# Landmark attention: the sums of the key features move from GpSimd to TensorE

**Profiler page.** How to read it: one execution, slowest core, us unless ns; L and a number is a source line. 1 busy time by engine, 2 the same in 40 slices (tenths; PEclk the granted TensorE clock), 3 DMA queues, 4 the chain that set the end, 5 groups by cost and what they waited for, 6 DMA issues and landing times. The chain is left out here.

```text
span 2740.2 us, 37674 instructions
## 1 busy us (share of the span) xinstructions
PE 2396.3 (87%) x13418; PEld 1032.8 (38%) x13418; DVE 1976.9 (72%) x4137; ACT 1440.3 (53%) x2836; POOL 385.9 (14%) x439
## 2 busy tenths in 40 slices
PE   5745699999999999999999999983889897766798
PEld 3422233333333343333333333322444444544455
DVE  3315599999988888998889888502555555999676
ACT  1322356666777777777777777770112113544454
POOL 3241000000000001100000000010111111343342
PEclk9876799999999999999999999995999998888799
DMA  3543200000300000400000000002011000000001
GB/s 97 183 161 96 87 11 20 4 8 11 87 11 11 11 11 30 112 15 11 11 11 11 5 5 5 5 12 89 27 29 40 25 21 1 1 1 1 1 24 39
DMA packets 93530, 91.70 MB, mean 33 GB/s; under 512 B 10400, under 2 KB 80816, under 8 KB 93360
## 3 DMA queue, kind: packets, MB, share of 16 engines
q1 hardware_dynamic: 93360, 89.48, 10.6%
HBM read 55.37 MB, written 33.82 MB: 33 GB/s over the span
## 5 line engine op out<-in xcount | busy, mean ns | idle before, releaser
L718 DVE TENSOR_REDUCE mx<-ps 128x1 f32<-128x512 f32 (+3 forms) x2304 | 1307.0, 638 | 230.7 <-PE ps L651 131.4
L700 ACT ACTIVATE pb<-ps 128x512 f32<-128x512 f32 (+3 forms) x2304 | 1087.3, 589 | 552.2 <-PE ps L669 550.3
L669 PE MATMUL ps<-qb,kb 98*128 98x512 bf16 (+3 forms) x2304 | 803.9, 367 | 48.4 <-DMA qb<-cr 36.0
L648 PE MATMUL ps<-kb,qb 96*128 96x512 bf16 (+3 forms) x2304 | 791.4, 369 | 49.3 <-POOL kb L739 39.7
L684 PE MATMUL ps<-pb,vb 128*32 128x512 f32 (+2 forms) x4608 | 516.3, 566 | 1.1 <-POOL pb L745 1.1
L669 PEld LDWEIGHTS ps<-qb,kb 98*128 98x128 bf16 x2304 | 218.0, 97 | 437.2 <-ACT pb L700 225.5
L648 PEld LDWEIGHTS ps<-kb,qb 96*128 96x128 bf16 x2304 | 220.4, 98 | 388.2 <-DVE mx L718 215.0
L745 POOL TENSOR_SCALAR_AFFINE_SELECT pb<-pb 128x512 f32<-128x512 f32 x128 | 81.3, 635 | 1551.0 <-ACT pb L700 1550.8
L875 PE MATMUL ps<-w_e,xt_c 128*128 128x512 f32 x512 | 239.8, 617 | 21.9 <-ACT xt_c L989 21.9
L684 PEld LDWEIGHTS ps<-pb,vb 128*32 128x32 f32 x4608 | 120.7, 109 | 232.3 <-issue 133.2
L1348 DVE SCALAR_TENSOR_TENSOR w_inv<-col_inv,sc_inv,w_inv 128x64 f32<-128x64 f32 x512 | 152.7, 371 | 2.3
(11 more groups left out here) (253 smaller groups left out, 1894.4 us busy)
## 6 DMA issues: line engine op xcount, KB each, us to landing
kb<-k_parts SPq DMA_DIRECT2D x192, 64.0 KB, 2.7
qb<-q_parts SPq DMA_DIRECT2D x192, 64.0 KB, 2.4
v_ones<-v_a SPq DMA_DIRECT2D x8, 1024.0 KB, 6.5
vb<-v_ones SPq DMA_DIRECT2D x32, 256.0 KB, 3.3
attn_sums<-ob SPq DMA_DIRECT2D x32, 256.0 KB, 2.1
q_parts<-part SPq DMA_DIRECT2D x24, 256.0 KB, 2.6
k_parts<-part SPq DMA_DIRECT2D x24, 256.0 KB, 4.6
x_a<-in_L_attn_x SPq DMA_DIRECT2D x8, 512.0 KB, 4.4
```

Source lines behind the costliest of these rows:

```text
L648: mm = pe.matmul(ps[:, bank, 0:wide], qb[0:KROWS, n % QSLOTS, j, s * P:(s + 1) * P], kb[g % 2][0:KROWS, j, b * T:b * T + wide], start=True ...
L669: pe.matmul(ps[:, u % SSLOTS, o:T], kb[g % 2][0:SROWS, j, c * P:(c + 1) * P], qb[0:SROWS, n % QSLOTS, j, o:T], start=True, stop=True).then ...
L700: act.activation(pb[:, q % PSLOTS, j, o:T], ps[:, u % SSLOTS, o:T], ACT.Exp).then_inc(sem["probs"], 1)
L718: dve.tensor_reduce(mx[:, n % 2, j, s, b:b + 1], ps[:, bank, 0:wide], AX, ALU.max).then_inc(sem["max_used"], 1)
```

**Timings so far.**

| what | before |
|---|---|
| median of 3 runs | 2743.26 us (2740.97 to 2751.27) |
| the profiled execution: its time, its span | 2742.2 us, 2740.2 us |
| busy TensorE (PE) | 2396.3 us, 87% of the span |
| busy VectorE (DVE) | 1976.9 us, 72% |
| busy ScalarE (ACT) | 1440.3 us, 53% |
| busy GpSimd (POOL) | 385.9 us, 14% |
| granted TensorE clock, share of full speed, mean | 0.936 |

**Computes.**

```python
landmarks = K[:, :, landmark_idx, :]
Phi_Q = jnp.exp(-_sq_dists(Q, landmarks) / temperature)      # per head: 4096 x 64
Phi_K = jnp.exp(-_sq_dists(K, landmarks) / temperature)
W_kernel = jnp.exp(-W_sq / temperature) + REG * jnp.eye(64)
Z = jnp.einsum('bhnk,bhnd->bhkd', Phi_K, V)
Y = jnp.linalg.solve(W_kernel, Z)
out_unnorm = jnp.einsum('bhnk,bhkd->bhnd', Phi_Q, Y)
Phi_K_sum = jnp.sum(Phi_K, axis=-2)[..., None]               # sum over the 4096 keys
norm = jnp.maximum(jnp.einsum('bhnk,bhko->bhno', Phi_Q, jnp.linalg.solve(W_kernel, Phi_K_sum)), 1e-10)
out = (out_unnorm / norm).transpose(0, 2, 1, 3).reshape(b, n, 256) @ Wo.T + bo
```

**Modification.** TensorE adds the key features up: behind the products of each 128 tokens it runs four matmuls with a 128 x 32 tile of ones as the stationary operand, into the second half of the bank ZP. GpSimd no longer keeps `acc`; its additions of `bo` go to the query part, one ahead of each tile's clamps. The eight matmuls that summed `acc` over the partitions are replaced by two more transposes.

```diff
-        acc = sb("acc", [P, H * M])
+        zero = sb("zero", [P, T])
-        zt = sb("zt", [P, 2, P])
+        zt = sb("zt", [P, 4, P])
@@ TensorE, products(i, s)
+                    for j in range(4):
+                        mm = pe.matmul(ps[32 * j:32 * j + 32, ZP, 2 * P:4 * P], k.ones[:, :], phk[s][:, 2 * j * P:2 * (j + 1) * P],
+                                       start=False, stop=True, tile_position=(0, 32 * j), skip_group_check=True)
                     mm.then_inc(sem["z_ps"], 1)
@@ TensorE, after the sweeps
-                pe.wait_ge(sem["acc"], SUB * NT)
-                for r in range(PAIRS):
-                    mm = pe.matmul(ps[:, PV, 2 * P + r:2 * P + r + 1], acc[:, r * P:(r + 1) * P], k.ones[:, :], start=True, stop=True)
                 pe.wait_ge(sem["zt"], 1)
-                for c in range(2):
+                for c in range(4):
                     tr = pe.transpose(ps[:, PV, c * P:(c + 1) * P], zt[:, c, :], k.ident[:, :])
@@ VectorE
                 def add_attention(i):
-                    if i == 0:
-                        dve.wait_ge(qsem["bo"], NT)
+                    dve.wait_ge(qsem["bo"], i + 1)
...
-                dve.tensor_copy(zt[:].rearrange("p c m -> p (c m)"), ps[:, ZP, 0:2 * P]).then_inc(sem["zt"], 1)
+                dve.tensor_copy(zt[:].rearrange("p c m -> p (c m)"), ps[:, ZP, :]).then_inc(sem["zt"], 1)
...
-                ch.step(dve.tensor_copy(z[:, :, DH:], bc(ps[:, PV, 2 * P:2 * P + PAIRS], 2, [P, PAIRS, 2])))
+                sums = ps[:, PV, 2 * P:4 * P].rearrange("p (e j x) -> p j e x", e=2, j=4)[:, :, :, 0]
+                ch.link(dve.tensor_copy(z[:, :, DH:].rearrange("p (j e) n -> p j e n", e=2), bc(sums, 3, [P, 4, 2, 2])))
@@ ScalarE, features(i, s)
                         act.wait_ge(sem["z_ps"], n - SUB + 1)
-                        act.wait_ge(sem["acc"], n - SUB + 1)
@@ GpSimd
-                for i in range(NT):
-                    for s in range(SUB):
-                        pool.wait_ge(sem["phi"], SUB * i + s + 1)
-                        pool.tensor_tensor(acc[:], acc[:], phk[s], ALU.add).then_inc(sem["acc"], 1)
-                        pool.wait_ge(sem["acc"], SUB * i + s + 1)
-                    xb = k.x2[:, i * SUB:(i + 1) * SUB, :]
-                    pool.tensor_tensor(xb, xb, bc(k.bo1[:, :], 1, [P, SUB, D]), ALU.add).then_inc(qsem["bo"], 1)
-                    pool.wait_ge(qsem["bo"], i + 1)
                 for i in range(NT + 1):
                     if i < NT:
+                        xb = k.x2[:, i * SUB:(i + 1) * SUB, :]
+                        if i == 0:
+                            pool.wait_ge(sem["inv"], 2)
+                        pool.tensor_tensor(xb, xb, bc(k.bo1[:, :], 1, [P, SUB, D]), ALU.add).then_inc(qsem["bo"], 1)
+                        pool.wait_ge(qsem["bo"], i + 1)
                         for r in range(PAIRS):
                             pool.wait_ge(qsem["exp"], PAIRS * i + r + 1)
@@ the constant
-        k.neghalf, k.ones = sb("neghalf", [P, SUB]), sb("ones", [P, 1])
+        k.neghalf, k.ones = sb("neghalf", [P, SUB]), sb("ones", [P, 2 * DH])
```

More of the change, by code:

```diff
@@ L1038, in nystrom @@
     names = ["ones", "lk", "wl", "l_ps", "w_ps", "n_ps", "rows_ps", "bias_ps", "la_sq", "la", "relu", "w_in", "dve",
-             "k_ps", "k_in", "kn_ps", "kn_in", "v_ps", "v_in", "c_ps", "clamp", "phi", "z_ps", "acc", "zero",
+             "k_ps", "k_in", "kn_ps", "kn_in", "v_ps", "v_in", "c_ps", "clamp", "phi", "z_ps", "zero",
              "row", "piv", "inv", "t_ps", "t_in", "zt", "zt_ps", "z", "y_ps", "y"]
@@ L1256, in _ @@
                 pe.wait_ge(sem["zero"], 1)
-                pe.matmul(ps[:, ZP, :], acc[:, 0:P], acc[:, 0:T], start=True, stop=True)
+                pe.matmul(ps[:, ZP, :], zero[:, 0:P], zero[:, :], start=True, stop=True)
                 for i in range(NT):
@@ L1435, in _ @@
                 dve.wait_ge(sem["zt_ps"], 1)
-                ch.step(dve.tensor_copy(z[:, :, DH:], bc(ps[:, PV, 2 * P:2 * P + PAIRS], 2, [P, PAIRS, 2])))
+                sums = ps[:, PV, 2 * P:4 * P].rearrange("p (e j x) -> p j e x", e=2, j=4)[:, :, :, 0]
+                ch.link(dve.tensor_copy(z[:, :, DH:].rearrange("p (j e) n -> p j e n", e=2), bc(sums, 3, [P, 4, 2, 2])))
                 for a in range(2):
                     ra = slice(64 * a, 64 * a + 64)
-                    ch.step(dve.tensor_tensor(z[ra, :, 0:DH], bc(ps[ra, PV, 2 * P:2 * P + PAIRS], 2, [64, PAIRS, DH]),
+                    ch.step(dve.tensor_tensor(z[ra, :, 0:DH], z[ra, :, DH:DH + 1].broadcast_to([64, PAIRS, DH]),
                                               k.bv1[ra].rearrange("p (r a d) -> p r a d", a=2, d=DH)[:, :, a, :], ALU.mult))
@@ L1563, in _ @@
                 ch = Chain(pool, qsem["pool"])
-                pool.memset(acc[:], 0.0).then_inc(sem["zero"], 1)
+                pool.memset(zero[:], 0.0).then_inc(sem["zero"], 1)
                 pool.wait_ge(sem["zero"], 1)
```

**After the run.** New time over old: 0.9739, so faster.

The changed kernel takes 2672.86 us (median of 4 runs, 2667.34 to 2677.28) against 2743.16 us before: ratio 0.9739, 95% interval 0.9713 to 0.9765, some 70 us off.

What follows compares the result with a forecast made beforehand. VectorE, slowed by GpSimd, was taken to pace the sweeps, with TensorE becoming the longer chain after the change. 2743 us less 40 in the sweeps, less 1 at the handover, plus 6 in the queries gave 2708 us, range 2693 to 2727.

Steps and rivals of the forecast that it cites:

- GpSimd's 40 additions hold the sweeps for about 2.1 us each, some 80 in all: Landmark inverse's 64 sweeps: 32 sums and eight bo additions each hold VectorE about 2.1 us, some 80 us; all are removed.
- TensorE becomes the longer chain, and the sweeps take 203 us: Sweeps: TensorE, at 193 us with the added matmuls, outlasts VectorE's 156; the stage takes 203 us, 40 us off.
- 174 us for TensorE's own work: Sweeps: TensorE's existing work, taken as about 243 us less 69 us idle waiting for updates.
- 19 us for the ones: Sweeps: 32 times four added matmuls of 256 columns in four column groups, 0.6 us each time.
- 10 us for an uneven spread of work over the sweeps: Sweeps: heavy ones delay their pivot, light ones cannot go below 2.43 us, so 193 us becomes 203.
- the clock should not fall: TensorE, with fewer gaps, should not run at a lower granted clock than before; no time was given for it.
- 1 us off at the handover: After the sweeps: eight column sums that waited for the last GpSimd sum give way to two transposes and a wider copy.
- 6 us for the bo additions in the query stage: Queries: seven holds of about 2.1 us beside VectorE's normalisation, 15 us at most; 6 charged because TensorE is nearly full.

**Why the prediction had the direction right and only half the size.**

**The main cause.** GpSimd's two-operand additions held VectorE, which paced the elimination sweeps of the kernel before: an instruction of VectorE that met an addition took some 2 us longer. Its three instructions with all operands in SBUF took 76.6 us longer in the kernel before than in the changed one, and the sweeps went from 246.2 to 172.2 us. With 32 additions of the same size put back beside the new matmuls, reading unrelated data and with no user, the kernel took 2743.6 us, the time of before. With memsets in their place, which read nothing, it took 2670.6 us (one run).

The Trainium skill, on the page "SBUF — State Buffer", section "SBUF: two separate sides", says that VectorE and GpSimd have a pair of ports to SBUF in common as "an exclusive lock, not a bandwidth split", and that a VectorE instruction with two SBUF inputs meets it only against a GpSimd instruction that reads SBUF. The traces agree with it: beside additions the two-input updates and subtractions were held about 2 us each (up to 2.47 us for an update and 2.26 for a subtraction), beside memsets not at all (279 ns an update on average, as with GpSimd idle).

**GpSimd's 40 additions hold the sweeps for about 2.1 us each, some 80 in all: right in the price, a little high in the count.** The three lines were 76.6 us longer. Only 38 of the additions had begun inside the sweeps, the last of them 0.3 us before their end, where it held the instruction behind them (2.97 us against 1.08). That leaves 2.1 us for each of the other 37.

**TensorE becomes the longer chain, and the sweeps take 203 us: this step failed in its size.** TensorE did become the longer chain, but its need was put too high. The 203 were 174 us for TensorE's own work, 19 us for the ones, and 10 us for an uneven spread of work over the sweeps. All three terms were too large, the first by most.
- TensorE's own work took 153.8 us, 20 under the term: so long was it busy in the sweeps of the changed kernel with the ones left out, with the same 1088 matmuls that took 175.7 us before. The 174 us had been read off the stretch of before, in which TensorE was granted 0.83 of its clock. There TensorE stood still while VectorE was held, and ran its next matmuls at half speed:

```profile
2404.08 0.69 PE L1165 MATMUL ps<-w_inv,spread 128*128 128x64 f32 x2 [7.95 <-DVE w_inv L1348]
2404.56 3.73 PE L1125 MATMUL ps<-xn3t,wk 128*128 128x512 f32 x4
...
2412.63 1.94 PE L1125 MATMUL ps<-xn3t,wk 128*128 128x512 f32 x4
```

  Behind a wait of 7.95 us four matmuls took 3.73 us, and 1.94 us some 8 us later; the granted clock was 0.50 in the first of these pieces (2404.5 to 2408.3) and 1.00 in the second (2412 to 2416). So a part of the "work" was itself a result of the holds. The prediction said only that the clock should not fall; it rose to 0.98.
- The ones added 12.6 us to TensorE's busy time (166.4 us with them, 153.8 without), 6 less than charged. The idea was right that the four column groups overlap: four matmuls of 256 columns take 0.61 us. But the 0.6 us charged is the length of such a group by itself, and it also overlaps the products in front of it: they take 0.65 us, and the ones start 0.46 us after them.
- The unevenness left TensorE idle for 5.8 us (172.2 less 166.4), 4 less than charged. Most of that is in the last tile, which has little work for TensorE: there it waits for VectorE, and the tile's 19.4 us are eight times VectorE's 2.43. In the six middle tiles TensorE never stands still.

20, 6 and 4 are, rounded, the 31 us between 203 and 172. The sum had also started from 243 us for the sweeps of before, which were 246.2 us long.

**1 us off at the handover: right in the number, in part by luck.** From the last sweep to the first copy of the solved sums it takes 12.3 us instead of 13.3. The prediction had the eight column sums wait for the last GpSimd sum. They did not: that sum was over at 2559.2 us and they began at 2561.3. What went is their own time on TensorE:

```profile
2556.60 2.63 POOL L1577 TENSOR_TENSOR acc<-acc,area 128x1024 f32<-128x1024 f32 x1 [1.41 <-ACT area L1497]
...
2561.26 1.84 PE L1300 MATMUL ps<-ones,acc 128*128 128x1 f32 x16
```

**6 us for the bo additions in the query stage: wrong, they cost nothing.** The queries take 186.2 us against 187.1, and less the handover's 1 us they are unchanged. The prediction had treated every VectorE instruction as open to a hold. These pieces of the changed kernel's timeline have additions of bo beside VectorE's normalisation:

```profile
2509.88 2.37 POOL L1578 TENSOR_TENSOR x<-x,bo 128x1024 f32<-128x1024 f32 x1
...
2510.69 0.69 DVE L1364 TENSOR_TENSOR area<-ps,area 128x512 f32<-128x512 f32 x1
...
2511.30 0.68 DVE L1361 TENSOR_SCALAR area<-ps 128x512 f32<-128x512 f32 x1
...
2531.76 2.35 POOL L1578 TENSOR_TENSOR x<-x,bo 128x1024 f32<-128x1024 f32 x1
2531.93 3.35 DVE L1362 RECIPROCAL area<-area 128x512 f32<-128x512 f32 x1
```

Three VectorE instructions start while GpSimd adds, and each has its usual length. The first two read PSUM; the third reads one SBUF operand, and starts 0.17 us after the addition. With the bo additions alone moved out of the sweeps the kernel gained 9 us (2736.1 against 2745.0), 12.2 in the sweeps, and its VectorE work in the query part stayed at 120.4 us.

**What stays open.** By the stretches the change is worth 74.9 us; the medians differ by 70.3. The first pivot row comes at 2306.9 us before and at 2307.7 with the bo additions alone moved, but between 2311.8 and 2317.2 in the four kernels with the wider tile of ones. That tile may move the addresses of what is allocated behind it; whether this matters was not tested. Runs of one kernel scatter by 10 us too, and no run separated the two.

**What to carry to other kernels.**

An addition on GpSimd is not free because GpSimd is idle: ask what VectorE does beside it, and whether those instructions take all their operands from SBUF. Move such work to a stretch where VectorE reads PSUM, or to TensorE if its columns can overlap in groups. When a stage waits on one engine, do not take the other engine's busy time as its need: with the waits gone TensorE's clock may come back, and the same matmuls then take less time (here 153.8 us instead of 175.7).

**What was not expected of the hardware.**

- One-operand instructions on VectorE differ. The scaling of 128 x 8 was held beside additions (up to 2.19 us) and beside memsets (0.98 us against 0.23), while the reciprocal of 128 x 512, with one SBUF operand as well, kept its 3.35 us beside an addition. Which property divides them no run here shows.
- Two-operand updates did not slow at all beside 57.5 us of memsets on GpSimd in the sweeps, though both write to SBUF.
